# A decoder of two layers: the second layer's time mix, its norms and the next queries in one stage, and all rests of the last mixture on VectorE

## The edit

The four stages `es`, `tm`, `x1q` and `ms` become one, `time_layer_stage`. Nothing goes through memory between them; the rows are normed on ScalarE (scale and offset from VectorE), ScalarE scales the earlier token, VectorE adds, and the bound on the keys (60) is taken after the exponential instead of before. The sequences are unrolled and interleaved: while sequence b goes out, b + 2 comes in. In the mixture the two down rests of a tile move from GpSimd to VectorE, piece 3 is rounded at the end of the tile before and its rest made at the start of its own tile, and the rests of pieces 2 and 5 come after the last activations.

```diff
 # mixture, GpSimd
-            def split(i):
-                for q in range(2):
-                    pool.wait_ge(down_rounded, i * 2 + q + 1)
-                    slot = slot_of[PAIRS + q]
-                    nc.gpsimd.tensor_tensor(down_lo[:, i % 2, q].rearrange("p f d -> p (f d)"), staged[:, slot],
-                                            down_hi[:, i % 2, q].rearrange("p f d -> p (f d)").bitcast(FP32),
-                                            op=ALU.subtract).then_inc(down_split, 1)
...
 # mixture, ScalarE
-                        for p in ((0,), (1, 4), (2, 5), (3,))[pair]:
+                        for p in ((0,), (1, 4), (2, 5), ())[pair]:
                             round_piece(i + 1, 1 - par, slot_of[p], p)
                 round_act(i, PAIRS - 1)
                 if not last_tile:
                     round_x(i + 1, 1 - par)
+                    round_piece(i + 1, 1 - par, slot_of[3], 3)
...
 # mixture, VectorE
+                split_piece(i, par, slot_of[3], 3)
                 for pair in range(PAIRS):
...
                     if pair:
                         split_act(i, pair - 1)
-                    if not last_tile:
-                        split_piece(i + 1, 1 - par, slot_of[pair], pair)
+                    if not last_tile and pair < PAIRS - 1:
+                        p = (0, 1, 4)[pair]
+                        split_piece(i + 1, 1 - par, slot_of[p], p)
                 split_act(i, PAIRS - 1)
                 if not last_tile:
+                    split_piece(i + 1, 1 - par, slot_of[2], 2)
                     split_x(i + 1, 1 - par)
+                    split_piece(i + 1, 1 - par, slot_of[5], 5)
```

More of the change, by code:

```diff
@@ L1310, in _, with time_layer_stage @@
                                         weight[:, e].unsqueeze(2).to_broadcast([P, 2, D]), op=ALU.mult).then_inc(made_done, 1)
-def rows_norm_stage(nc, name, y, x, x_t, ident):
+def time_layer_stage(nc, name, y_rows, x, ident, w, mix, decay, first, wo, q_w, q_bias, dst, mask, mask_t, mask_q, mask_k,
+                     ident_bf):
+    TURN, KEYS, VALUES, OUT = 0, 2, 4, 6
+    LARGEST = math.exp(60.0)
     with ExitStack() as ctx:
@@ L1317, in rows_norm_stage @@
         sem = lambda n: ctx.enter_context(nc.semaphore(f"{name}_{n}"))
[L1318 to L1325, removed]
+        rows, raw = sb("rows", [P, 2, SC, D]), sb("raw", [P, 2, SC, S], I32)
@@ new lines, in time_layer_stage @@
+        xs = sb("xs", [P, 2, KC, S + 1])
+        mixed, before = sb("mixed", [P, 2, KC, S]), sb("before", [P, KC, S])
+        w_sb, wo_sb, q_w_sb, q_b = sb("w", [P, 3, KC, D]), sb("wo", [P, KC, D]), sb("q_w", [P, KC, D]), sb("q_b", [P, 2])
+        mix_sb, unmix = sb("mix", [P, KC]), sb("unmix", [P, KC])
+        rate, now, rates = sb("rate", [P, KC]), sb("now", [P, KC]), sb("rates", [P, KC, S])
+        tiny, eps = sb("tiny", [P, 1]), sb("eps", [P, 1])
+        k_sb, receptance = sb("k", [P, 2, KC, S]), sb("receptance", [P, 2, KC, S])
@@ new lines, in time_layer_stage @@
+        kv_sb = sb("kv", [P, KC, S])
+        past_k, past_kv = sb("past_k", [P, KC, S + 1]), sb("past_kv", [P, KC, S + 1])
+        below, above = sb("below", [P, KC, S]), sb("above", [P, KC, S])
+        y = sb("y", [P, 2, KC, S])
+        summed_rows, xt = sb("summed", [P, 2, SC, D]), sb("xt", [P, 2, KC, S])
+        hi, lo = sb("hi", [P, 2, 2, S], F32R), sb("lo", [P, 2, 2, S], F32R)
+        stats, moments = (sb(n, s) for n, s in (("stats", [P, 2, TT, 6]), ("moments", [P, 2, TT, 2])))
+        rstd, offset = sb("rstd", [P, 2, TT]), sb("offset", [P, 2, TT])
@@ new lines, in time_layer_stage @@
+        ps = ctx.enter_context(nc.psum_tensor(f"{name}_ps", [P, 8, 512], FP32))
+        consts_loaded, w_loaded, late_loaded, masks_loaded = (
+            sem(n) for n in ("consts_loaded", "w_loaded", "late_loaded", "masks_loaded"))
+        rows_loaded, stored = ([sem(f"{n}{j}") for j in range(2)] for n in ("rows_loaded", "stored"))
+        consts, acts, rates_done, masks_done = (sem(n) for n in ("consts", "acts", "rates_done", "masks_done"))
+        a_stats, a_moments, a_root, a_scaled, a_normed, a_turned, kept, before_done, mixed_done = (
+            sem(n) for n in ("a_stats", "a_moments", "a_root", "a_scaled", "a_normed", "a_turned", "kept", "before_done", "mixed_done"))
@@ L1326, in rows_norm_stage @@
+        queries_ready, hi_done, lo_done = (sem(n) for n in ("queries_ready", "hi_done", "lo_done"))
         block = ctx.enter_context(nc.Block())
@@ L1329, in _ @@
         def _(sp):
-            for b in range(B):
[L1331 to L1335, removed]
+            tiles = lambda source: source.rearrange("(k p) f -> p k f", p=P)
@@ new lines, in load_rows @@
+            def load_rows(b):
+                sp.dma_start(rows[:, b % 2], y_rows[b * S:(b + 1) * S].rearrange("(c p) d -> p c d", p=P))\
+                  .then_inc(rows_loaded[b % 2], 16)
+            load_rows(0)
+            for tile, source in ((mix_sb, mix), (rate, decay), (now, first)):
+                sp.dma_start(tile[:], source).then_inc(consts_loaded, 16)
+            for i in range(3):
+                sp.dma_start(w_sb[:, i], tiles(w[i])).then_inc(w_loaded, 16)
+            load_rows(1)
@@ new lines, in _ @@
+            for i, source in enumerate((mask, mask_t)):
+                sp.dma_start(raw[:, i], source.rearrange("(c p) t -> p c t", p=P)).then_inc(masks_loaded, 16)
+            sp.dma_start(wo_sb[:], tiles(wo)).then_inc(late_loaded, 16)
+            sp.dma_start(q_w_sb[:], tiles(q_w)).then_inc(late_loaded, 16)
+            sp.dma_start(q_b[:], q_bias).then_inc(late_loaded, 16)
+            for b in range(2, B):
+                sp.wait_ge(a_normed, (b - 1) * SC)
+                load_rows(b)
@@ L1337, in _ @@
+            for b in range(B):
+                for m in range(2):
+                    sp.wait_ge(lo_done, 2 * b + m + 1)
+                    store_heads(sp, dst, (0, 1, 0), (hi[:, b % 2, m], lo[:, b % 2, m]), m, b, stored[b % 2])
+            for par in range(2):
+                sp.wait_ge(stored[par], 96 * (B // 2))
         @block.gpsimd
         def _(pool):
-            nc.gpsimd.memset(eps[:], LN_EPS).then_inc(eps_ready, 1)
+            nc.gpsimd.memset(eps[:], LN_EPS).then_inc(consts, 1)
@@ L1341, in _, with turn_rows @@
+            nc.gpsimd.memset(tiny[:], 1e-9).then_inc(consts, 1)
+            nc.gpsimd.memset(xs[:, :, :, 0:1], 0.0).then_inc(consts, 1)
+            nc.gpsimd.memset(past_k[:, :, 0:1], 0.0).then_inc(consts, 1)
+            nc.gpsimd.memset(past_kv[:, :, 0:1], 0.0).then_inc(consts, 1)
         @block.tensor
         def _(pe):
-            for b in range(B):
[L1344 to L1349, removed]
+            def turn_rows(b):
+                if b >= 3:
+                    pe.wait_ge(xt_done, b - 2)
+                if b:
+                    pe.wait_ge(kept, b)
+                for sc in range(SC):
+                    pe.wait_ge(a_normed, b * SC + sc + 1)
+                    for k in range(KC):
+                        last = nc.tensor.transpose(ps[:, TURN + k, sc * P:(sc + 1) * P], x[:, b * SC + sc, k * P:(k + 1) * P],
+                                                   ident[:])
+                last.then_inc(a_turned, 1)
@@ new lines, in project, with project_rows @@
+            def project(b, i, bank):
+                for m in range(2):
+                    for k in range(KC):
+                        last = nc.tensor.matmul(ps[:, bank + m], w_sb[:, i, k, m * P:(m + 1) * P], mixed[:, b % 2, k],
+                                                start=(k == 0), stop=(k == KC - 1))
+                    last.then_inc((keys_ready, values_ready, receptance_ready)[i], 1)
+            def project_rows(b):
+                pe.wait_ge(mixed_done, (b + 1) * KC)
+                if b:
+                    pe.wait_ge(receptance_done, 2 * b)
+                project(b, 0, KEYS)
+                if b:
+                    pe.wait_ge(kv_done, 2 * b)
+                project(b, 1, VALUES)
+                if b == 0:
+                    turn_rows(1)
+                pe.wait_ge(exp_done, 2 * b + 2)
+                project(b, 2, KEYS)
@@ new lines, in way_out @@
+            def way_out(b):
+                pe.wait_ge(y_done, 2 * b + 2)
+                if b:
+                    pe.wait_ge(lo_done, 2 * b)
+                for sc in range(SC):
+                    for k in range(KC):
+                        last = nc.tensor.matmul(ps[:, OUT + sc // 2, sc % 2 * D:(sc % 2 + 1) * D],
+                                                y[:, b % 2, k, sc * P:(sc + 1) * P], wo_sb[:, k],
+                                                start=(k == 0), stop=(k == KC - 1))
+                    if sc % 2:
+                        last.then_inc(out_ready, 1)
@@ new lines, in turn_normed @@
+            def turn_normed(b):
+                pe.wait_ge(kept, min(b + 3, B))
+                if b:
+                    pe.wait_ge(xt_done, b)
+                for sc in range(SC):
```

(156 more changed lines are left out.)

160 lines of the change are left out of this document (69 added, 91 removed).

## The program it belongs to

```python
x = _layernorm(x + L0_ffn(x))                     # experts; its sum is the scratch y0
# L1_attn, the time mix:
xs = jnp.pad(x, ((0, 0), (1, 0), (0, 0)))[:, :-1]
xm = x * time_mix + xs * (1.0 - time_mix)
k = jnp.exp(jnp.minimum(xm @ Wk, 60.0)); v = xm @ Wv; r = xm @ Wr      # shapes simplified
kv = k * v
wkv = depthwise_causal_conv(kv, w); wk = depthwise_causal_conv(k, w) + 1e-09
x = _layernorm(x + (sigmoid(r) * (wkv / wk)) @ Wo)
# L1_xattn: q = x @ Wq.T + bq, masked softmax attention over ctx; then a norm
# L1_ffn, the last mixture (8 experts, 2 of them per token):
gate, up = split(x @ gate_up_w[e].T)
out += (up * gelu(gate)) @ down_w[e].T * share
```

## Baseline

| | us |
|---|---|
| median of 3 runs | 2186.01 (2185.48 to 2189.46) |
| the profiled execution | 2182.16 |
| its span in the profile | 2180.4 |
| TensorE busy (matmul) | 1553.8 (71%) |
| VectorE busy | 1203.9 (55%) |
| ScalarE busy | 851.3 (39%) |
| GpSimd busy | 459.0 (21%) |

### Profiler output for the unedited kernel

The page is one execution under the profiler, slowest core; times in us unless marked ns, Lnnn a source line. Parts: engine busy times, 40 slices in busy tenths (PEclk is TensorE's granted clock), DMA queues, the critical chain, the costliest instruction groups (busy, mean ns, idle before and its releaser), DMA issues. The chain is left out here.

```text
span 2180.4 us, 26455 instructions
## 1 busy us (share of the span) xinstructions
PE 1553.8 (71%) x8836; PEld 990.6 (45%) x8858; DVE 1203.9 (55%) x2212; ACT 851.3 (39%) x1054; POOL 459.0 (21%) x401
## 2 busy tenths in 40 slices
PE   7937886648885459992445269999440599999994
PEld 4612332313333338882113123232340599999993
DVE  4638885558881241113692266774222577777774
ACT  2204776117773211111111125556211455556661
POOL 0010000010102014431520100000205344445441
PEclk9967999859996679996776669999665799999997
DMA  7562330243320157764002432220023677766763
GB/s 238 212 178 45 60 74 20 95 82 71 68 36 17 67 173 176 184 156 121 29 19 87 140 58 55 49 58 3 27 102 116 193 202 200 200 193 180 195 179 87
DMA packets 201454, 242.34 MB, mean 111 GB/s; under 512 B 27408, under 2 KB 144016, under 8 KB 201360
## 3 DMA queue, kind: packets, MB, share of 16 engines
q1 hardware_dynamic: 184992, 220.43, 34.9%
q0 software_dynamic: 14304, 18.65, 5.5%
q10 hardware_dynamic: 2064, 2.10, 0.3%
HBM read 172.51 MB, written 68.21 MB: 110 GB/s over the span
## 5 line engine op out<-in xcount | busy, mean ns | idle before, releaser
L1864 PE MATMUL mx_ps<-mx_x_hi,mx_up_hi 128*128 128x256 f32 x736 | 206.8, 281 | 13.7 <-DVE mx_x_lo L1957 13.7
L822 DVE CUSTOM_DVE_ANT_0 x1a_masked<-x1a_ps,mask_q 128x512 f32<-128x512 f32 x256 | 166.5, 688 | 81.6 <-PE x1a_ps L711 80.5
L1864 PE MATMUL mx_ps<-mx_x_lo,mx_up_hi 128*128 128x256 f32 x736 | 207.2, 282 | 0.0
L1864 PE MATMUL mx_ps<-mx_x_hi,mx_up_lo 128*128 128x256 f32 x736 | 206.7, 281 | 0.0
L1953 DVE TENSOR_TENSOR mx_up_lo<-mx_staged,mx_up_hi 128x1024 fp32r<-128x1024 f32 x92 | 162.7, 1769 | 53.8 <-ACT mx_up_hi L1906 52.9
L825 DVE TENSOR_REDUCE x0a_shift<-x0a_ps 128x1 fp32r<-128x512 f32 x256 | 164.7, 685 | 35.4 <-PE x0a_ps L711 26.8
L825 DVE TENSOR_REDUCE l0a_shift<-l0a_ps 128x1 fp32r<-128x512 f32 x256 | 164.7, 685 | 35.1 <-PE l0a_ps L711 26.5
L795 ACT ACTIVATE x1a_probs<-x1a_ps 128x1024 f32<-128x1024 f32 x128 | 124.4, 1022 | 121.8 <-PE x1a_ps L727 121.8
L795 ACT ACTIVATE l0a_probs<-l0a_ps 128x1024 f32<-128x1024 f32 x128 | 123.9, 1022 | 98.4 <-PE l0a_ps L723 95.8
L795 ACT ACTIVATE x0a_probs<-x0a_ps 128x1024 f32<-128x1024 f32 x128 | 123.8, 1022 | 72.6 <-PE x0a_ps L723 70.0
L1822 POOL TENSOR_TENSOR mx_down_lo<-mx_staged,mx_down_hi 128x1024 fp32r<-128x1024 f32 x46 | 131.3, 2872 | 78.7 <-ACT mx_down_hi L1909 78.7
(11 more groups left out here) (345 smaller groups left out, 3145.1 us busy)
## 6 DMA issues: line engine op xcount, KB each, us to landing
mx_staged<-in_L_ffn_gate_up_w SPq DMA_DIRECT2D x184, 256.0 KB
mx_staged<-in_L_ffn_down_w SPq DMA_DIRECT2D x46, 512.0 KB, 5.8
ee_up<-in_L_ffn_w SPq DMA_DIRECT2D x32, 512.0 KB, 5.0
x_k<-pr_x_hi SPq DMA_DIRECT2D x32, 256.0 KB
ee_down<-in_L_ffn_w SPq DMA_DIRECT2D x16, 512.0 KB, 3.8
l0a_q<-q_parts SPq DMA_DIRECT2D x32, 192.0 KB, 4.7
l0a_k<-l_k SPq DMA_DIRECT2D x32, 192.0 KB, 5.2
x0a_q<-q_parts SPq DMA_DIRECT2D x32, 192.0 KB, 4.8
```

The costliest lines, as they stand in the source:

```text
L822: nc.vector.tensor_tensor_reduce(masked[:, j], ps[:, bank], masks[0][:, sc], 1.0, LEAST, ALU.add, ALU.max, largest[:, m:m + 1]).then_inc(m ...
L1864: last = nc.tensor.matmul(ps[:, 2 * (pair % 2) + which, f * SLOTS:(f + 1) * SLOTS], w[:, par, pair, k, which, cols], x[:, par, k], start=( ...
```

## Measured

The kernel now needs 4.4% less time.

The changed kernel takes 2087.73 us (median of 4 runs, 2086.61 to 2093.08) where the kernel before took 2185.74 us (4 runs): a ratio of 0.9558, 95% interval 0.9538 to 0.9578, 98 us less. The profiled execution took 2086.75 us, its span is 2084.7 us.

The account below looks back on a forecast made before the run. VectorE's recurrence chain was to bound the fused stage, TensorE the mixture tile. 2186 - 55 (stage) - 36 (mixture) = 2095 us; with some kept back for unseen waits, 2099 us, range 2075 to 2128.

Parts of the forecast that it names:

- 31 us before the first recurrence: Fused stage, start: load, norm, turn and mix of two sequences, estimated at 31 us.
- 80 us of recurrence: Fused stage, VectorE: 8 halves of about 10 us each, with the bound on the keys after the exponential.
- three bridges of 16 us: Fused stage, between sequences' recurrences: VectorE waits for way out, turn, ScalarE's copies and root; 14 to 18 us each.
- 30 us behind: Fused stage, end: from the last recurrence to the stored queries, estimated at 30 us.
- The gain of 55 us: Experts to masked attention: the fused stage takes 189 us instead of 244.8 us for four stages.
- GpSimd's mixing: Old four stages: named with loads, stores and idle engines as what the old order loses; no size of its own.
- 17.3 us a tile, bound by TensorE: Mixture: with GpSimd's rests taken away, TensorE bounds a tile at about 17.3 us instead of 18.85.
- 36 us for 23 tiles: Mixture: total gain over 23 tiles once TensorE no longer waits for late rests.
- 16.6 us of TensorE work a tile: Mixture before: TensorE busy 383.25 of 436 us, read as 16.6 us of a tile.
- the change takes GpSimd's rests away: Mixture: GpSimd's down rests slow one VectorE rest of four to 3.43 instead of 1.22 us; moving them cures it.
- 13.5 us a tile: Mixture, VectorE's work after the change: 6 x 1.22 + 9 x 0.69 us, below TensorE's.
- The way to the slower side: Mixture: later rests free staged buffers late, weights land late, a tile takes 22 us, ending at 2203 us; slower 0.03.

## Afterwards

### Why the prediction was right, and where its reason was not

**Main cause.** The time fell from 2185.7 to 2087.7 us for two reasons that add. The fused stage takes 186.8 us where four stages took 244.8 (58.0 us), and a mixture tile takes 17.29 us where it took 18.85 (34.2 us over 22 tiles). With the fused stage and the mixture of before the kernel took 2124.95 us (0.9733 of before, against 0.9558 with both), and its tile again 18.84 us: that isolates the mixture's part. What cost time in the mixture was one VectorE rest a tile, held up by GpSimd's work (3.41 instead of 1.22 us) just ahead of the tile's last product; what cost time in the four stages were transfers and idle engines between them and ways out that ran one after the other.

**The stage: right in every term, with some luck.** The forecast was 189 us for the fused stage: 31 us before the first recurrence, 80 us of recurrence, three bridges of 16 us, 30 us behind. Measured were 31.2 us (1000.6 to 1031.8), 75.8 us (8 x 9.48), 46.9 us (11.5 + 19.8 + 15.6) and 32.8 us (1154.65 to 1187.43). The gain of 55 us came out as 58.0. Only the recurrence was worked out from a row; the 31, the 16 and the 30 us were estimates with no row behind them. Of the three bridges, each put at 14 to 18 us, two lie outside (11.5 and 19.8), and their errors cancel in the sum.

The row behind the recurrence was also a good one: 9.3 us was the first half of the first sequence. The second halves of the first three sequences took 11.5 us instead of 9.2, those in which GpSimd added up the next sequence's mixed tokens. A scan that took 1.20 us in the first half took 2.21 in the second. The rows of VectorE and of GpSimd there:

```profile
1065.79 2.21 DVE L1538 TENSOR_TENSOR_SCAN tm_past_kv<-tm_rates,tm_kv 128x512 f32<-128x512 f32 x1
```

```profile
1065.64 3.42 POOL L1469 TENSOR_TENSOR tm_mixed<-tm_mixed,tm_before 128x512 f32<-128x512 f32 x2
```

The fused stage leaves GpSimd idle there, and all eight halves take 9.48 us: the recurrence no longer loses 3 x 2.3, some 7 us, which the forecast had under "GpSimd's mixing" without a price. This is read from the traces; no run tried it alone. Where the gain comes from, in three parts of the path (us):

| | before | after | after without interleaving |
|---|---|---|---|
| first load to first recurrence | 51.3 | 31.2 | 30.0 |
| the recurrences with what lies between them | 91.7 | 122.9 | 99.3 |
| end of the last recurrence to the masked attention | 101.8 | 32.8 | 83.0 |
| sum | 244.8 | 186.8 | 212.3 |

The columns read so: the kernel after has more work between its recurrences (31 us more than before), and pays with it for an end that is 69 us shorter, since only the last sequence's way out lies there. With all four ways out put behind the recurrences, but still no transfer through memory between them, the kernel took 2113.63 us and the stage 212.3 us, so the interleaving is worth 25.5 us. The other 32.5 us come from fusing, 21.3 at the start and 18.8 at the end, less 7.6 in the middle. At the end, 11 to 13 us are the masks: put back alone into a stage of their own they made the kernel take 2100.42 us, 13.1 us more in this stretch, 7.48 of them VectorE idle for the mask load. At the start the kernel before normed, stored and loaded all rows again before the first projection (51.3 against 30.0 us); this part is read from traces and was not run by itself.

**The mixture: the size right, the reason only half.** The forecast was 17.3 us a tile, bound by TensorE; it is 17.29 us, and TensorE has no gap in it. The gain was put at 36 us for 23 tiles; the 22 that can be measured gave 34.2. That 17.3 came out to the hundredth is luck in part: the forecast read 16.6 us of TensorE work a tile from a stretch that runs 30 us past the last tile, where the 22 tiles alone show 392.75 / 22 = 17.85 us, and gave no working from 16.6 to 17.3. And the prediction gave as the cause that GpSimd's rests slow VectorE's, and as the cure that they are taken off GpSimd. With GpSimd making the down rests again, in the new order of pieces, the kernel took 2088.65 us and a tile 17.29 us: the same gain, although in 22 tiles GpSimd's work still holds up activation rests (1.84 us instead of 0.68 for one, about 2.45 instead of 1.48 for the last two). With all rests on VectorE in the old order it took 2089.23 us and 17.35 us a tile: the same gain again. The cost was the meeting of the two, GpSimd's rests and the old order. The kernel before shows it, on VectorE's timeline, on GpSimd's, and in what TensorE and its weight loads waited for (us in total, times, longest):

```profile
1837.60 0.69 DVE L1971 TENSOR_TENSOR mx_prod<-mx_ps,mx_gate 128x512 f32<-128x512 f32 x1 [0.40 <-PE mx_ps L1864]
1838.21 1.82 DVE L1963 TENSOR_TENSOR mx_act_lo<-mx_prod,mx_act_hi 128x512 fp32r<-128x512 f32 x1
1839.95 3.41 DVE L1953 TENSOR_TENSOR mx_up_lo<-mx_staged,mx_up_hi 128x1024 fp32r<-128x1024 f32 x1
1843.28 0.68 DVE L1971 TENSOR_TENSOR mx_prod<-mx_ps,mx_gate 128x512 f32<-128x512 f32 x1
```

```profile
1836.53 5.74 POOL L1822 TENSOR_TENSOR mx_down_lo<-mx_staged,mx_down_hi 128x1024 fp32r<-128x1024 f32 x2 [2.51 <-ACT mx_down_hi L1909]
```

```profile
PE mx_ps L1881 <- DVE mx_act_lo L1963: 21.7, 22, 1.0
PEld mx_ps L1881 <- DVE mx_act_lo L1963: 31.8, 44, 1.2
```

GpSimd's two rests run from 1836.53 to 1842.27. VectorE's rest that starts at 1839.95 ends at 1843.36, 1.09 us behind GpSimd's end. That is about its own time alone (1.22 us): by these times its work began only when GpSimd's had ended. The tile's last product, which waits behind it, starts at 1843.28; then the last activations' rests are late, and TensorE waits for them, 21.7 us over the mixture with 22 waits in TensorE's own queue and 31.8 us with 44 in that of its weight loads. The product at 1837.60, which reads one operand from PSUM, takes its 0.69 us in the midst of GpSimd's work. The Trainium skill's page "SBUF — State Buffer", section "Who interferes with whom", says that a VectorE instruction with two inputs in SBUF contends with a GpSimd instruction that reads SBUF, that the later one blocks until the earlier has ended, and that a VectorE instruction with at most one SBUF input, outside some faster modes, doesn't contend. The trace agrees on all three, with the 3.41 us and the 0.69 us above.

With one move alone, the third and fourth up rests behind the last activations' rests, and GpSimd's rests, ScalarE's order and all else of the old mixture left, the kernel took 2098.8 us and a tile 17.64 us: 26.5 of the 34.2 us. So three quarters of the mixture's gain come with the place of two rests in VectorE's order, and the move of work between engines was one of two ways to the same end. The place did two things at once: the rests stand behind the last product, and they no longer fall under GpSimd's work (2.35 us for both). Which of the two counts, no run tells. The step of the prediction that failed is "the change takes GpSimd's rests away", told as what makes the gain. Its count of VectorE's work, 13.5 us a tile and below TensorE's, held (288.18 / 22 = 13.1 us busy), though it counts nine short operations where a tile has ten.

**The point.** 2099 us was 11 us too high: 4 us were held back for waits that didn't come, the stage gave 3 us more than its terms and the 22 tiles 2 us less than the forecast for 23, and the rest, some 6 us, lies outside the two stretches (the trace of after begins the stage 2 us earlier by chance) and in the difference between the traced executions and the medians. The way to the slower side, staged buffers freed too late, did not occur: no tile of 22 us, and no wait of TensorE for weights after the first tile.

### What to carry to other kernels

When a tile is late on the engine that bounds it, look for the one operation that stands in front of the last value it needs: moving it behind that value, and out from under another engine's work, brought here 26.5 of 34.2 us and costs three lines. A GpSimd operation that reads SBUF is not free work beside VectorE: count the VectorE operations with two SBUF inputs that fall under it (here they took 3.41 us instead of 1.22, 1.84 instead of 0.68, 2.21 instead of 1.20), and see that what is late by that has slack before another engine needs it. A row of stages over several sequences pays a load, a store and a drain per stage; fuse them and let one sequence's way out run under the next one's long chain, and price the fused chain term by term, saying which terms come from a row: the one that did came out at 75.8 us for 80, and the others, estimates without a row, came out within 3 us, in part because errors cancelled.

### What the runs showed of the hardware that was not expected

A slow VectorE operation cost nothing by itself: with GpSimd's rests kept and activation rests of 1.84 us (0.68 alone) left in 22 tiles, a tile took the same 17.29 us as without any. And an operation beside GpSimd's can take nearly three times its own length (3.41 against 1.22 us) though the trace names no engine that ever waits for the GpSimd rests ahead of it; these kept their median (2.860 us before, 2.862 us in the new order). In the recurrence before, both engines were slow beside each other: a scan on VectorE took 2.21 us instead of 1.20, and the first operation of GpSimd's mixing took 3.52 us under a recurrence (1057.53 us), where the same operation took 1.55 us with VectorE idle (1038.48 us).
